# Softmax denominators by a transposing sum, reciprocals by way of DRAM, in a two-layer cross-attention kernel

## The chip, the cores and the metric

The kernel runs on one core of a Trainium2 chip. The metric is the device time of one execution in microseconds (us), the median of several runs. A second, profiled execution supplies the trace.

The engines are TensorE (PE in the rows, its weight loads PEld), VectorE (DVE), ScalarE (ACT), GpSimd (POOL) and SyncE (SP), which here only issues DMAs. Each engine works through its own instructions in order and waits on semaphores.

## The reference

Two cross-attention layers run one after the other on x (2 batches, 2048 queries, 512 channels) with one context (2 batches, 128 tokens, 1024 channels). Each layer is, with 16 heads of 64:

```
q = x @ Wq;  k = ctx @ Wk;  v = ctx @ Wv            (split into 16 heads)
logits = q k^T / 8 + col_bias                        (2048 x 128 for each head)
col_bias[:, tokens A] = -20 (1 - mask_A);  col_bias[:, tokens B] = -20 (1 - mask_B)
out = softmax(logits) v;  y = out @ Wo + bo + x
```

The softmax denominator is the sum of 128 exponentials for each head and query. It is the part that the change touches.

## The kernel before

**Tiling.** The 4096 rows (2 batches x 2048) form 8 chunks of 512 queries; two layers make 16 chunks. Heads go in pairs, 8 to a chunk, so there are 128 pairs, and a pair is one step k of the main loop (`for k in STEPS`, with ten more steps to drain it). Before the loop the kernel projects the keys and values of both layers (the first 130 us or so). Arithmetic near fp32 is had by splitting each fp32 tensor into a high and a low part (x_hi/x_lo, o_hi/o_lo, ...) and adding three matmuls for each product.

**One step.** All engines run the same loop over k, at different lags. On TensorE step k holds `logits_a(k+1)` (L473), `logits_b(k)` (L486), `probs_v(k-1)` (L506), in every fourth step `denominators` (L515), then half of `project_out` (L524), `turn_maxima(k+1)` (L496), the other half of `project_out`, and `project_q(k+3)` (L455).

**The maxima.** Softmax needs a maximum for each query. VectorE takes it over blocks of 32 tokens with its transposing reduction (`block_max`, L804), TensorE turns the small result (L496), VectorE reduces it again (`full_max`, L812), and SP copies it as one row into the operand qb (`max_row`, L372). `logits_b(k)` waits for that row (`mrow_in`), so a late row holds TensorE up.

**The denominators before.** The exponentials of a pair are probs[token, head, query]. ScalarE copies one half of the tokens across (`halves`, L694), GpSimd adds the other half to it (`folds`, L956), and after four pairs TensorE multiplies the four folded tiles with a 0/1 matrix into a 128 x 512 bank (`denominators`, L515). VectorE takes the reciprocal of the whole bank (L883). SP spreads one pair's reciprocals to 128 partitions, one DMA of 256 KB for each pair and step (`spread`, L386). VectorE multiplies the pair's output by them (`normalise`, L876), ScalarE takes its high part (L708) and GpSimd its low part (L963).

**What sets the order.** The order on every engine is written out by hand. SP's matters most here: in each step it issues the copies of the query operand (`dup_q`, L363 and L365), one `spread`, one `max_row`, then loads and stores. All of these stand in one queue; where SP waits for one, those behind it wait too. When the batch changes, at steps 28 and 32, 60 and 64, 92 and 96, SP also issues the nine DMAs of `load_k` (L280, L287) right behind `max_row`.

**Lags.** `normalise(k-6)`, ScalarE's `o_high(k-6)` and GpSimd's `o_low(k-6)` belong to step k; `project_out` of step k is u = k-10.

Of the kernel before, what the change touches and what calls it, by code (L numbers as in the profile page):

```python
# [12 lines left out]
P = 128  # L13
# [4 lines left out]
def two_cross_attentions(nc, xT, ctxT, masks, Wk, Wv, Wq0, Wq1, Wo, bo, idx, yT):  # L18
# [34 lines left out]
    sup_d = nc.dram_tensor("sup_d", (4, HW), F32, kind="Internal").ap()  # L53
    x1_d = nc.dram_tensor("x1_d", (C, ROWS), F32, kind="Internal").ap()

    with ExitStack() as ctx:
# [23 lines left out]
        fold = sb("fold", [P, 4, Q], F32)  # L80
# [5 lines left out]
        rec = sb("rec", [P, Q], F32)  # L86
        bc = sb("bc", [P, 2, Q], F32)
# [4 lines left out]
        ssel = sb("ssel", [P, 32], F32)  # L92
# [11 lines left out]
        v_s = [bc[:, :, :], fold[:, 2:4, :]]  # L104
        tok = rec
        ind = fold[:, 0:2, :].rearrange("p a n -> p (a n)")
# [4 lines left out]
        ints = fold[:, 2, :].bitcast(I32)  # L111
# [48 lines left out]
        half_done = sem("half_done")  # L160
        fold_done = sem("fold_done")
# [3 lines left out]
        bc_in = [sem(f"bc_in{i}") for i in range(2)]  # L165
        bcl_in = [sem(f"bcl_in{i}") for i in range(2)]
# [23 lines left out]
        BIAS_STEPS = 3 + 4 + 3 + 4  # L190
        DVE_CONSTS = BIAS_STEPS + LAYERS * (2 * NI + 2 + 2)
        POOL_CONSTS = 10
# [49 lines left out]
        def _(sp):  # L242
# [131 lines left out]

            def spread(k):
                i, n = k % 4, k // 4

                sp.wait_ge(rec_done, n + 1)
                if k < 2:
                    sp.wait_ge(v_out, 16 * B * LAYERS)  # L380
                if k >= LAST - 2:
                    dst, done = fold[:, k % 2, :], bcl_in[k % 2]
                else:
                    need(sp, on_done, k - 1)
                    dst, done = bc[:, k % 2, :], bc_in[k % 2]
                sp.dma_start(dst,  # L386
                             rec[32 * i:32 * i + 32, :].unsqueeze(1).to_broadcast([32, 4, Q])).then_inc(done, 16)
# [46 lines left out]
        def _(pe):  # L434
# [175 lines left out]
        def _(act):  # L610
# [109 lines left out]
            for k in STEPS:  # L720
# [8 lines left out]
                if ok(k):  # L729
                    halves(k)  # L730
# [273 lines left out]
```

## Time and profile before

| what | value |
|---|---|
| median of 3 runs | 1162.06 us (1160.9 to 1164.2) |
| the profiled execution's own time | 1166.67 us |
| its span | 1164.9 us |
| busy: PE / PEld / DVE / ACT / POOL | 97% / 67% / 68% / 58% / 48% |
| share of the chain that ended last | PE 89%, DMA 4%, DVE 2%, issue 2% |
| PE's clock | 0.9 to full in nearly all slices |

Busy time counts an engine as working while an instruction is in it. The chain is followed back from the last instruction to what released each step, so its shares say which engine set the end. Idle time of an engine that is not on the chain costs nothing.

### The profile page before, as it was taken

The page shows a single profiled execution, that of the slowest core. Times are in us where ns is not written, and L with a number is a line of the kernel's source. Part 1 is how long each engine was busy: PE and PEld are TensorE (multiplying, and loading weights), DVE is VectorE, ACT ScalarE, POOL GpSimd, SP SyncE. Part 2 cuts the span into 40 slices and gives each one's busy share as a digit, 9 for nine tenths or more (in the row PEclk, how much of TensorE's full clock was granted, in tenths as well). Part 3 has the DMA queues.
Part 4 walks back from the last instruction along what each step waited for, and adds up shares of the span by engine and source line. Part 5 has one row for each costly group of instructions (what it writes and reads, how often), then busy time and mean ns, then how long its engine had stood idle before and what let it go on. Part 6 is the DMA issues. An engine that isn't in the chain of part 4 may idle for free.

```text
span 1164.9 us, 16953 instructions
## 1 busy us (share of the span) xinstructions
PE 1126.1 (97%) x5056; PEld 784.0 (67%) x5056; DVE 793.4 (68%) x1098; ACT 680.6 (58%) x1166; POOL 560.7 (48%) x400
## 2 busy tenths in 40 slices
PE   6988989999999999999999999999999999999988
PEld 6886645766666666676666666667666666666657
DVE  7654587677676666767776776777676767667764
ACT  4443686656565566656665665656665656656551
POOL 2000355645545464555555466555454554655552
PEclk9998999999999999999999999999999999999999
DMA  7995455363555546364655655353546455453633
GB/s 254 310 273 170 139 126 133 78 153 77 150 140 132 136 98 155 68 168 98 187 142 145 169 129 145 82 156 84 148 121 176 104 121 127 98 146 79 159 74 100
DMA packets 94761, 161.66 MB, mean 139 GB/s; under 512 B 18512, under 2 KB 34000, under 8 KB 94672
## 3 DMA queue, kind: packets, MB, share of 16 engines
q1 hardware_dynamic: 93696, 158.42, 53.1%
q10 hardware_dynamic: 912, 2.12, 0.5%
q8 instruction: 43, 0.70, 0.2%
q14 instruction: 46, 0.38, 0.1%
q0 software_dynamic: 64, 0.03, 0.0%
HBM read 69.75 MB, written 23.13 MB: 80 GB/s over the span
## 4 chain that ended last, share of the span: by engine, by line
PE 89%; DMA 4%; DVE 2%; issue 2%; SPq 1%; ACT 1%; POOL 1%; DVEq 0%; ACTq 0%; POOLq 0%
PE bank L524 31%; PE bank L455 29%; PE bank L506 10%; PE bank L473 5%; PE bank L486 5%; PE bank L515 3%; PE bank L572 3%; PE bank L562 3%; DMA o_f<-Wk 2%; PE bank L496 1%; DMA qa<-qa 1%; SPq L287 1%; DMA v_d<-fold 1%; DVE o_lo L824 0%; DMA res<-Wk 0%
## 5 line engine op out<-in xcount | busy, mean ns | idle before, releaser
L956 POOL TENSOR_TENSOR fold<-fold,probs 64x512 f32<-64x512 f32 x256 | 380.9, 1488 | 535.5 <-ACT fold L694 517.1
L625 ACT CAST qa<-bank 64x512 fp32r<-64x512 f32 x256 | 148.7, 581 | 209.6 <-PE bank L455 206.5
L804 DVE TRANSPOSE_TENSOR_REDUCE mred<-bank 128x16 f32<-128x512 f32 x256 | 167.7, 693 | 145.5 <-PE bank L473 144.9
L524 PE MATMUL bank<-o_hi,wo_hi 128*128 128x512 f32 x512 | 224.0, 438 | 2.3 <-DVE res L891 1.8
L524 PE MATMUL bank<-o_lo,wo_hi 128*128 128x512 f32 x512 | 201.4, 393 | 0.0
L524 PE MATMUL bank<-o_hi,wo_lo 128*128 128x512 f32 x512 | 200.4, 391 | 0.0
L963 POOL TENSOR_TENSOR o_lo<-o_f,o_hi 128x512 fp32r<-128x512 f32 x128 | 170.6, 1333 | 27.9 <-ACT o_hi L708 10.6
L524 PEld LDWEIGHTS bank<-o_hi,wo_hi 128*128 128x128 f32 x512 | 96.1, 188 | 128.1 <-issue 74.6
L796 DVE TENSOR_TENSOR qb<-bank,qa 64x512 fp32r<-64x512 f32 x256 | 171.4, 669 | 14.2 <-ACT qa L625 9.9
L708 ACT CAST o_hi<-o_f 128x512 fp32r<-128x512 f32 x128 | 79.5, 621 | 155.8 <-DVE o_f L876 155.4
L694 ACT COPY fold<-probs 64x512 f32<-64x512 f32 x256 | 158.5, 619 | 10.5 <-PE bank L515 5.0
L455 PE MATMUL bank<-x_hi,wq_hi 128*128 128x512 f32 x512 | 141.1, 396 | 5.2 <-issue 5.1
L683 ACT ACTIVATE probs<-bank 128x512 f32<-128x512 f32 x256 | 138.9, 595 | 10.7 <-PE bank L486 7.3
L506 PE MATMUL bank<-probs,v 128*64 128x512 f32 x512 | 139.0, 621 | 0.0
L455 PE MATMUL bank<-x_lo,wq_hi 128*128 128x512 f32 x512 | 138.5, 392 | 0.1
L455 PE MATMUL bank<-x_hi,wq_lo 128*128 128x512 f32 x512 | 138.5, 393 | 0.0
L876 DVE TENSOR_TENSOR o_f<-o_f,bc 128x512 f32<-128x512 f32 x126 | 130.7, 1037 | 0.5 <-DMA bc<-rec 0.5
L883 DVE RECIPROCAL rec<-bank 128x512 f32<-128x512 f32 x32 | 107.4, 3357 | 22.2 <-DMA bc<-rec 21.6
L455 PEld LDWEIGHTS bank<-x_hi,wq_hi 128*128 128x128 f32 x512 | 95.9, 189 | 27.3 <-issue 5.7
L455 PEld LDWEIGHTS bank<-x_hi,wq_lo 128*128 128x128 f32 x512 | 97.1, 190 | 21.2
L455 PEld LDWEIGHTS bank<-x_lo,wq_hi 128*128 128x128 f32 x512 | 97.1, 190 | 21.0 <-DVE x_lo L789 0.6
L524 PEld LDWEIGHTS bank<-o_lo,wo_hi 128*128 128x128 f32 x512 | 96.1, 188 | 22.5
(86 smaller groups left out, 1200.2 us busy)
## 6 DMA issues: line engine op xcount, KB each, us to landing
bc<-rec SPq DMA_DIRECT2D x126, 256.0 KB, 3.6
qa<-qa SPq DMA_DIRECT2D x128, 128.0 KB, 2.2
qb<-qa SPq DMA_DIRECT2D x128, 128.0 KB, 2.3
x_f<-x_d SPq DMA_DIRECT2D x36, 256.0 KB, 3.2
x_f<-xT SPq DMA_DIRECT2D x32, 256.0 KB, 3.3
res<-xT SPq DMA_DIRECT2D x32, 256.0 KB, 3.6
x_d<-res SPq DMA_DIRECT2D x32, 256.0 KB, 3.4
res<-x_d SPq DMA_DIRECT2D x28, 256.0 KB, 3.4
```

The lines of the kernel that those rows point to most:

```text
L455: mm = pe.matmul(q_bank(k)[:, :], wt[:, i, t, :], xx[:, t, :], start=(n == 0), stop=(n == 3 * XT - 1))
L506: mm = pe.matmul(pv_ps[h * D:(h + 1) * D, :], v[:, hd * D:(hd + 1) * D], probs[:, k % 2, h, :], start=True, stop=True)
L524: mm = pe.matmul(out_bank(u)[:, :], wt[:, hf, t, kk, :], oo[:, 4 * hf + kk, :], start=(kk == 0 and n == 0), stop=(kk == 3 and n == 2))
L625: nc.scalar.copy(qa[0:D, buf, h, :], q_bank(k)[h * D:(h + 1) * D, :]).then_inc(qhi_done, 1)
L683: nc.scalar.activation(probs[:, k % 2, h, :], lg_ps[k % 2][h][:, :], ACT.Exp).then_inc(p_done, 1)
L694: nc.scalar.copy(fold[h * D:(h + 1) * D, k % 4, :], probs[(1 - h) * D:(2 - h) * D, k % 2, h, :])\
L796: nc.vector.tensor_tensor(qb[0:D, buf, h, :], q_bank(k)[h * D:(h + 1) * D, :], qa[0:D, buf, h, :], ALU.subtract).then_inc(qlo_done, 1)
L804: nc.vector.tensor_reduce(mred[:, buf, 16 * h:16 * h + 16], lg_ps[buf][h][:, :].rearrange("p (b q) -> p b q", q=32), AX_X, ALU.max, apply_ ...
L876: nc.vector.tensor_tensor(o_f[:, k % OBUF, :], o_f[:, k % OBUF, :], by, ALU.mult).then_inc(on_done, 1)
L883: nc.vector.reciprocal(rec[:, :], sum_ps[:, :]).then_inc(rec_done, 1)
L956: nc.gpsimd.tensor_tensor(fold[at, k % 4, :], fold[at, k % 4, :], probs[at, k % 2, h, :], ALU.add).then_inc(fold_done, 1)
L963: nc.gpsimd.tensor_tensor(o_lo[:, i, :], o_f[:, k % OBUF, :], o_hi[:, i, :], ALU.subtract).then_inc(o_done, 1)
```

## The change

The four pairs' denominators are now summed by VectorE: its transposing reduction is applied to probs itself, two instructions for each pair (`sums`), and leaves partial sums over 32 tokens in a 128 x 128 tile `dsum`. One matmul with a 0/1 matrix `comb` of 32 columns adds the four partial sums and gives a 128 x 32 result, of which VectorE takes the reciprocal. SP writes it into a DRAM tensor `rows_d` with four DMAs (`rows_of`), so that each head's 512 reciprocals lie there as one row, four times over, and `spread` reads it back from there to 128 partitions. `bc` has four buffers instead of two. `normalise` moves from VectorE to GpSimd; `folds` and `halves` are gone. `rows_of` stands at the end of every fourth step; the spreads of its four pairs follow in the next three steps, two in the first of them.

```diff
+    rows_d = nc.dram_tensor("rows_d", (2, 8, 4, Q), F32, kind="Internal").ap()
...
+            def rows_of(n):
+
+                sp.wait_ge(rec_done, n + 1)
+                for i in range(4):
+                    need(sp, bc_in[i], 16 * (n - 1))
+                for r in range(4):
+                    sp.dma_start(rows_d[n % 2, :, r, :], rec[:, :]).then_inc(row_in, 16)
+
             def spread(k):
                 i, n = k % 4, k // 4
 
-                sp.wait_ge(rec_done, n + 1)
-                if k < 2:
+                if k < 4:
                     sp.wait_ge(v_out, 16 * B * LAYERS)
-                if k >= LAST - 2:
-                    dst, done = fold[:, k % 2, :], bcl_in[k % 2]
-                else:
-                    need(sp, on_done, k - 1)
-                    dst, done = bc[:, k % 2, :], bc_in[k % 2]
-                sp.dma_start(dst,
-                             rec[32 * i:32 * i + 32, :].unsqueeze(1).to_broadcast([32, 4, Q])).then_inc(done, 16)
+                sp.wait_ge(row_in, 64 * (n + 1))
+                need(sp, on_done, k - 3)
+                sp.dma_start(bc[:, i, :], rows_d[n % 2, 2 * i:2 * i + 2, :, :].rearrange("h r q -> (h r) q")
+                             .unsqueeze(1).to_broadcast([8, 16, Q]))\
+                  .then_inc(bc_in[i], 16)
...
-                if 0 <= k - NORM + 1 < LAST - 4:
-                    spread(k - NORM + 1)
-                if k == LAST:
-                    for j in range(LAST - 4, LAST):
-                        spread(j)
+                if k % 4 == 1 and ok(k - 5):
+                    spread(k - 5)
+                    spread(k - 4)
+                if k % 4 > 1 and ok(k - 4):
+                    spread(k - 4)
...
+                if k > 0 and k <= LAST and k % 4 == 0:
+                    rows_of(k // 4 - 1)
...
             def denominators(n):
 
-                pe.wait_ge(fold_done, 8 * n + 8)
+                pe.wait_ge(ds_done, 8 * n + 8)
                 need(pe, rec_done, n)
-                for j in range(4):
-                    mm = pe.matmul(sum_ps[32 * j:32 * j + 32, :], ssel[:, :], fold[:, j, :], start=True, stop=True)
-                mm.then_inc(sum_done, 1)
+                pe.matmul(sum_ps[:, 0:32], dsum[:, n % 2, :], comb[:, :], start=True, stop=True).then_inc(sum_done, 1)
...
-            def halves(k):
...
-            def normalise(k):
-                if k >= LAST - 2:
-                    dve.wait_ge(bcl_in[k % 2], 16)
-                    by = fold[:, k % 2, :]
-                else:
-                    dve.wait_ge(bc_in[k % 2], 16 * (k // 2 + 1))
-                    by = bc[:, k % 2, :]
-                dve.wait_ge(oun_done, k + 1)
-                nc.vector.tensor_tensor(o_f[:, k % OBUF, :], o_f[:, k % OBUF, :], by, ALU.mult).then_inc(on_done, 1)
+            def sums(k):
+                need(dve, sum_done, k // 4 - 1)
+                for h in range(2):
+                    dve.wait_ge(p_done, 2 * k + h + 1)
+                    nc.vector.tensor_reduce(dsum[:, k // 4 % 2, 32 * (k % 4) + 16 * h:32 * (k % 4) + 16 * h + 16],
+                                            probs[:, k % 2, h, :].rearrange("p (b q) -> p b q", q=32), AX_X, ALU.add,
+                                            apply_transpose=True).then_inc(ds_done, 1)
 
             def reciprocals(n):
                 dve.wait_ge(sum_done, n + 1)
 
-                for b in range(2):
-                    need(dve, bc_in[b], 16 * 2 * n)
-                nc.vector.reciprocal(rec[:, :], sum_ps[:, :]).then_inc(rec_done, 1)
+                need(dve, row_in, 64 * n)
+                nc.vector.reciprocal(rec[:, :], sum_ps[:, 0:32]).then_inc(rec_done, 1)
...
-            def folds(k):
...
+            def normalise(k):
+                pool.wait_ge(bc_in[k % 4], 16 * (k // 4 + 1))
+                pool.wait_ge(oun_done, k + 1)
+                nc.gpsimd.tensor_tensor(o_f[:, k % OBUF, :], o_f[:, k % OBUF, :], bc[:, k % 4, :], ALU.mult).then_inc(on_done, 1)
...
             for k in STEPS:
-                if ok(k):
-                    folds(k)
                 if ok(k - NORM):
+                    normalise(k - NORM)
                     o_low(k - NORM)
```

SP's queue before, steps 28 and 29 (the first change of batch): from `max_row(29)` to `max_row(30)`.

```order
L372 DMA qb<-mrow 1x32x32
L280 DMA ka<-ext_d 32x8x128
L287 DMA ka<-kh_d 64x4x128 x2
L287 DMA ka<-kl_d 32x4x128 x2
L287 DMA kb<-kh_d 64x4x128 x2
L287 DMA kb<-kl_d 32x4x128 x2
L363 DMA qa<-qa 32x1024
L365 DMA qb<-qa 32x1024
L386 DMA bc<-rec 128x1x512
L372 DMA qb<-mrow 1x32x32
```

The same place in the changed kernel (lines here are one higher; L382 is `rows_of`, L391 `spread`):

```order
L373 DMA qb<-mrow 1x32x32
L281 DMA ka<-ext_d 32x8x128
L288 DMA ka<-kh_d 64x4x128 x2
L288 DMA ka<-kl_d 32x4x128 x2
L288 DMA kb<-kh_d 64x4x128 x2
L288 DMA kb<-kl_d 32x4x128 x2
L382 DMA rows_d<-rec 8x16x32 x4
L364 DMA qa<-qa 32x1024
L366 DMA qb<-qa 32x1024
L391 DMA bc<-rows_d 128x1x512 x2
L373 DMA qb<-mrow 1x32x32
```

Between the two rows of maxima there are now four DMAs to `rows_d` and one more spread, and the two spreads wait for the four to have landed.

VectorE before, one step with a reciprocal (step 72, which also splits a slice of weights, L902, and adds an output tile, L896):

```order
L804 TENSOR_REDUCE mred<-bank 128x16 x2
L796 TENSOR_TENSOR qb<-bank,qa 64x512 x2
L812 TENSOR_REDUCE mrow<-bank 32x32
L876 TENSOR_TENSOR o_f<-o_f,bc 128x512
L883 RECIPROCAL rec<-bank 128x512
L902 TENSOR_TENSOR wo_lo<-w_st,wo_hi 128x512
L896 TENSOR_TENSOR res<-bank,res 128x512
```

And in the changed kernel (L868 is `sums`, L876 now the reciprocal):

```order
L800 TENSOR_REDUCE mred<-bank 128x16 x2
L792 TENSOR_TENSOR qb<-bank,qa 64x512 x2
L808 TENSOR_REDUCE mrow<-bank 32x32
L868 TENSOR_REDUCE dsum<-probs 128x16 x2
L876 RECIPROCAL rec<-bank 128x32
L895 TENSOR_TENSOR wo_lo<-w_st,wo_hi 128x512
L889 TENSOR_TENSOR res<-bank,res 128x512
```

The multiplication has left VectorE, two reductions stand in its place, and the reciprocal covers 32 columns instead of 512.

## Rows read from the trace of the kernel before

**Rows 1.** Groups of instructions; busy us, mean ns of one, idle before and releaser.
```profile
L956 POOL TENSOR_TENSOR fold<-fold,probs 64x512 f32<-64x512 f32 x256 | 380.9, 1488 | 535.5 <-ACT fold L694 517.1
L963 POOL TENSOR_TENSOR o_lo<-o_f,o_hi 128x512 fp32r<-128x512 f32 x128 | 170.6, 1333 | 27.9 <-ACT o_hi L708 10.6
L804 DVE TRANSPOSE_TENSOR_REDUCE mred<-bank 128x16 f32<-128x512 f32 x256 | 167.7, 693 | 145.5 <-PE bank L473 144.9
L876 DVE TENSOR_TENSOR o_f<-o_f,bc 128x512 f32<-128x512 f32 x126 | 130.7, 1037 | 0.5 <-DMA bc<-rec 0.5
L883 DVE RECIPROCAL rec<-bank 128x512 f32<-128x512 f32 x32 | 107.4, 3357 | 22.2 <-DMA bc<-rec 21.6 <-PE bank L515 0.6
L708 ACT CAST o_hi<-o_f 128x512 fp32r<-128x512 f32 x128 | 79.5, 621 | 155.8 <-DVE o_f L876 155.4
L524 PEld LDWEIGHTS bank<-o_hi,wo_lo 128*128 128x128 f32 x512 | 96.9, 189 | 12.3
L515 PE MATMUL bank<-fold,ssel 128*32 128x512 f32 x256 | 34.1, 605 | 0.7 <-POOL fold L956 0.7
```

**Rows 2.** Stretches: length, busy us of each engine (x instructions), clock, DMA, GB/s.
```profile
129.21:185.14 55.93, 50.19 (x206) 29.89 (x206) 44.02 (x63) 44.72 (x79) 32.74 (x23) 0.97 0.56 138
160.00:1120.00 960.00, 948.50 (x4134) 641.25 (x4133) 676.43 (x942) 587.49 (x1032) 516.86 (x360) 1.00 0.52 128
```

**Rows 3.** Chain, an ordinary stretch: start us, us, what.
```profile
525.21 1.01 PE bank L506 x4
526.22 1.00 PE bank L515 x8
...
528.80 0.11 PE bank L496
...
533.93 1.01 PE bank L506 x4
```

**Rows 4.** SP's queue at the first change of batch: start us, us, line.
```profile
333.36 0.53 SPq L372 DMA_DIRECT2D qb<-mrow  x1
...
338.33 1.08 SPq L287 DMA_DIRECT2D kb<-kl_d  x2
339.51 0.57 SPq L363 DMA_DIRECT2D qa<-qa  x1
...
340.81 0.62 SPq L386 DMA_DIRECT2D bc<-rec  x1
341.52 0.55 SPq L372 DMA_DIRECT2D qb<-mrow  x1
```

**Rows 5.** Issues in 341.5 to 342: KB each, us to landing.
```profile
qb<-mrow SPq DMA_DIRECT2D x1, 4.0 KB, 3.2
```

**Rows 6.** Chain behind it.
```profile
345.32 0.45 PE bank L486 x2
```

**Rows 7.** Time to landing of all 128 maxima rows (L372).
```profile
DMA to landing us min/median/max: 1.6/2.4/4.0
```

**Rows 8.** Issues of the whole run, the spread.
```profile
bc<-rec SPq DMA_DIRECT2D x126, 256.0 KB, 3.6
```

**Rows 9.** SP's queue at the second load of that change of batch.
```profile
375.46 0.55 SPq L372 DMA_DIRECT2D qb<-mrow  x1
```

**Rows 10.** Chain behind it.
```profile
379.57 1.13 PE bank L486 x2
```

**Rows 11.** SP's queue in an ordinary step.
```profile
534.28 0.52 SPq L363 DMA_DIRECT2D qa<-qa  x1
...
537.57 0.53 SPq L372 DMA_DIRECT2D qb<-mrow  x1
```

**Rows 12.** TensorE in the first steps of the loop, with its wait.
```profile
180.48 0.27 PE L496 MATMUL bank<-ident,mred 128*32 128x128 f32 x1 [2.74 <-DVE mred L804]
```

**Rows 13.** Chain at the end.
```profile
1118.72 2.52 issue
...
1134.16 27.46 PE bank L524 x120
```

More of the change, by code:

```diff
@@ L78, in two_cross_attentions @@
         probs = sb("probs", [P, 2, 2, Q], F32)
-        fold = sb("fold", [P, 4, Q], F32)
+        bc = sb("bc", [P, 4, Q], F32)
         o_f = sb("o_f", [P, OBUF, Q], F32)
@@ L85, in two_cross_attentions @@
         w_st = sb("w_st", [P, WBUF, 4, P], F32)
-        rec = sb("rec", [P, Q], F32)
-        bc = sb("bc", [P, 2, Q], F32)
+        tok = sb("tok", [P, T], F32)
+        v_st = sb("v_st", [P, 2, Q], F32)
+        dsum = sb("dsum", [P, 2, P], F32)
+        rec = sb("rec", [P, 32], F32)
         mred = sb("mred", [P, 2, 32], F32)
@@ L103, in two_cross_attentions @@
         k_lo = [probs[:, m // 2, m % 2, :] for m in range(4)]
-        v_s = [bc[:, :, :], fold[:, 2:4, :]]
-        tok = rec
-        ind = fold[:, 0:2, :].rearrange("p a n -> p (a n)")
+        v_s = [v_st[:, :, :], bc[:, 2:4, :]]
+        ind = bc[:, 0:2, :].rearrange("p a n -> p (a n)")
         ind_a, ind_b, ind_n = (ind[:, i * T:(i + 1) * T] for i in range(3))
@@ L110, in two_cross_attentions @@
         row_s = ind[:, 3 * T + 64:3 * T + 128]
-        ints = fold[:, 2, :].bitcast(I32)
+        ints = bc[:, 2, :].bitcast(I32)
         ext = o_f[:, 4, 0:LAYERS * T].rearrange("p (l t) -> p l t", l=LAYERS)
@@ L164, in two_cross_attentions @@
         rec_done = sem("rec_done")
-        bc_in = [sem(f"bc_in{i}") for i in range(2)]
-        bcl_in = [sem(f"bcl_in{i}") for i in range(2)]
+        row_in = sem("row_in")
+        bc_in = [sem(f"bc_in{i}") for i in range(4)]
         on_done = sem("on_done")
@@ L683, in exps @@
                     nc.scalar.activation(probs[:, k % 2, h, :], lg_ps[k % 2][h][:, :], ACT.Exp).then_inc(p_done, 1)
-            def halves(k):
-                if k % 4 == 0:
-                    need(act, sum_done, k // 4)
-                if k == 2:
-                    act.wait_ge(v_out, 16 * B * LAYERS)
-                for h in range(2):
-                    act.wait_ge(p_done, 2 * k + h + 1)
-                    nc.scalar.copy(fold[h * D:(h + 1) * D, k % 4, :], probs[(1 - h) * D:(2 - h) * D, k % 2, h, :])\
-                      .then_inc(half_done, 1)
             def copy_o(k):
@@ L765, in tables @@
                 link(nc.vector.tensor_scalar(ident[:, :], tok[:, 0:P], row_s[:, 0:1], None, ALU.is_equal))
+                link(nc.vector.tensor_tensor(comb[:, :], ident[:, 0:32], ident[:, 32:64], ALU.add))
+                for n in (64, 96):
+                    link(nc.vector.tensor_tensor(comb[:, :], comb[:, :], ident[:, n:n + 32], ALU.add))
                 for n, lo in enumerate((EXT, EXT + 2)):
@@ L912, in _ @@
                     split_x(k // PAIRS + 1)
-                if ok(k - NORM):
-                    normalise(k - NORM)
+                if ok(k):
+                    sums(k)
                 if k > 0 and k <= LAST and k % 4 == 0:
```

36 lines of the change are left out of this document (9 added, 27 removed).

## The prediction

> **What bounds the kernel now.** I read the stretches first, then the chain, the groups, and SP's queue. From 160 to 1120 us TensorE is busy 948.5 of 960 us at full clock, VectorE 676, ScalarE 587, GpSimd 517 [rows 2]. In the chain an ordinary step is nothing but TensorE's own instructions, and only every fourth step has the denominators, 1.00 us more: from one `probs_v` to the next across them it is 533.93 - 525.21 = 8.72 us, so 7.72 without [rows 3]. So what leaves VectorE, ScalarE or GpSimd is worth nothing there. What counts is TensorE's own time, and whatever makes it wait. Two places already make it wait: the loop's first steps, where VectorE is late (one wait of 2.74 us for L804) [rows 12], and the changes of batch, where SP's queue is full. There the chain leaves TensorE and goes through SP's DMAs. A wait of 2.52 us near the end, again for the row of maxima, stays as it is [rows 13].
>
> **1. The denominators' matmuls.** Four matmuls of 512 columns in two passes each go, 1.00 us a group [rows 3]. At step k the denominators also wait for the last `sums`, not for the fold. One matmul with a 128 x 128 stationary tile and 32 moving columns comes, also fp32 in two passes. No row shows one. Below it lies the maxima's turn, 0.11 us for one pass of 128 columns with a narrow load [rows 3]. Above it lie three exposed loads of 0.189 us (both passes and the next matmul's) [rows 1], some 0.6 us with the little streaming. I take 0.35, nearer to two loads half hidden. Saved 32 x 0.65 = 20.8 us, with ends of 32 x 0.4 = 12.8 and 32 x 0.89 = 28.5.
>
> The weight load of 128 columns takes 0.189 us in the row [rows 1]. The Trainium skill (TensorE: Matmul & The Clock Gate, LDWEIGHTS) reckons columns / 1.2 in ns, 107 here; by an estimate from it the group would cost about 0.25 us and the saving be 24 us. The trace's duration is kept.
>
> **2. The changes of batch.** This is the price. `logits_b(k)` needs `max_row(k)`. At step 28 `max_row(29)` goes out at 333.36, `load_k`'s nine DMAs fill SP until 339.4, then come two `dup_q`, one spread and `max_row(30)` at 341.52, which lands 3.2 us later, at 344.7 [rows 4, 5]. TensorE wants it at 345.32 [rows 6]: 0.6 us to spare. Now four `rows_of` DMAs stand behind `load_k`, at 0.5 to 0.6 us of issue each (the row of maxima takes 0.55) [rows 4], 2.2 in all, and a second spread, 0.65. That alone puts `max_row(30)` 2.9 later. Then the first spread waits for the last of the four to land. That one goes out 1.2 us of `dup_q` plus its own 0.55 before the spread could; a small DMA lands in 1.6 to 4.0 us, median 2.4 [rows 7], so the wait adds 0 to 1.5 us. The row's own flight behind two spreads of 256 KB may grow by 0.5. TensorE stalls 2.9 + 0.6 + 0.3 - 0.6 = 3.2 us (1.9 to 4.3). At step 32 the row of maxima is already what TensorE waits for: issued at 375.46, at most 4.0 in flight, used at 379.57 [rows 7, 9, 10]. Nothing is to spare, so 3.8 us (2.5 to 5.3). What is queued behind the wait: `max_row`, then loads of x, v and the mask rows; only the first is urgent. Three of each: 3 x 3.2 + 3 x 3.8 = 21 us, ends 13 and 29.
>
> A time to land of 2.4 us for a tiny DMA is the median row [rows 7]. The Trainium skill (DMA: Bandwidth & Descriptors, on where the fixed cost goes) puts about 2.0 us on every DMA, mostly the write receipt, heaviest towards HBM, which is where `rows_d` lies; by its 2.0 the stalls would shrink by at most 0.4 each, by a heavier receipt they grow. No row of this kernel shows a write to DRAM of 128-byte pieces.
>
> **3. The same queue in ordinary groups.** There SP has room. In the step after the denominators `dup_q` goes out at 534.28 and `max_row` at 537.57 [rows 11]; shifted by the 0.65 saved, two spreads follow `dup_q` and end at about 536.1, when the maximum is ready too. The row then lands behind the second spread, which needs some 3.6 us [rows 8], at 539.5 to 540.3; TensorE's `logits_b` comes at about 540.5 (it starts 0.45 before `probs_v`: 533.93 - 0.45 + 7.72 - 0.65). So mostly no stall. Where loads of x, y and the residual stand ahead of `rows_of` (half the groups) it may be a few tenths. I take 2 us in all, ends 0 and 13 (26 groups at 0.5).
>
> **4. The loop's start.** Until the first output projection a step of TensorE is short: 7.72 less one unit of 2.75 (27.46 us for ten) [rows 13], about 5.0 us. Nine steps take 55.9 us, in which VectorE is busy 44.0 [rows 2]; with two groups 9 x 5.0 + 2 = 47 would do. The excess of 9 us is VectorE's: two reciprocals of 3.36 us, the split of x, the slices. Now a reciprocal of 32 columns costs 3357 x 32 / 512 = 210 ns plus a fixed part, some 0.27 us; two `sums` come to each step at the price of the same reduction from PSUM, 0.69 us [rows 1]; the multiplication goes. That is about 5 us of VectorE in each step, just TensorE's pace. But here steps are short for SP: `max_row(6)` and `max_row(10)` stand behind the landing of the rows and two spreads, about 3 us of stall each. So some 52.7 us remain of 55.9; without the 1.3 already counted for two groups, 1.9 of it. I take -3, ends -6 and +2, since the split's delay overlaps the first stall.
>
> **5. The tail.** Behind the last denominators TensorE has 27.46 us of projections without a wait [rows 13]. That is 2.75 us a unit. The last four pairs must be normalised before unit 124, six units later, and their parts are needed up to 18.5 us after. Now: reciprocal 0.4, four issues to 2.7, landing at 4.5, spread to 8.1. GpSimd then does both the product and the low part, 1.29 each on an idle machine (mean 1.33) [rows 1], with ScalarE's 0.62 [rows 1] and 0.2 of handing over between: 3.4 us a pair, 8.1 + 4 x 3.4 = 21.8. Stall 3.3. The wait of 0.7 for the last fold goes [rows 1]. Net +2.6, ends -0.7 and +6.
>
> **At nothing.** VectorE in the body: 676 - 238 + 186 = 624 of 960 us, under TensorE's time; if `sums` cost 1.0 instead of 0.69 it would be 700, still hidden. `sums(k-1)` follows the maxima's second reduction, so by TensorE's 7.72 us step it ends about 5.5 us into step k-1, some 4 us before the denominators that want it. GpSimd: -381, +171. ScalarE loses the copies. Exponentials now wait for `sums` two steps back, long done.
>
> **Sum.** -20.8 + 21 + 2 - 3 + 2.6 = +1.8 us. On the profiled execution's own 1166.67 that is 1168.5; it was 4.6 above the median of 1162.06, so I set 1164 against the median.
>
> **Rivals.**
> - *A, every group stalls.* The two spreads, now out of DRAM, push the row of maxima past its use in all groups. For it: only about 0.5 us of slack by item 3, and rows of maxima in flight for 4.0 us [rows 7]. Against: landings of 1.7 to 2.8 us are the rule in quiet steps. It decides from a landing of 540.5. At 0.8 us for each of 26 groups it adds 20.8 - 2: 1183 us, slower.
> - *B, the changes of batch hardly cost.* The four DMAs issue in 0.35 us and the rows land before `dup_q` ends: the stalls halve, 1164 - 11 = 1153, and with a cheap matmul 1148. Against: the count of DMAs in the queue is fixed.
> - *C, VectorE bounds.* Reductions out of SBUF take over 1.0 us, because GpSimd works on SBUF at the same time: L876's mean of 1037 ns [rows 1] suggests such meetings. It would cost 9 x 0.6 at the start and a little after the splits, 1171. Against: the reduction reads one tensor, and GpSimd is busy less.
>
> **How the numbers follow.** Forecast 0.60, with 1155 to 1173 as its own range (roots of the squared half-widths, 8, 8, 6, 4, 3, cut to what is likely together). A 0.17, B 0.15, C 0.08. Within 0.3% means within 3.5 us, about what runs can tell from none: 1158.6 to 1165.5. In the forecast's own case faster 0.27, same 0.37, slower 0.36. With B faster, A slower, C mostly slower: faster 0.16 + 0.15 + 0.01 = 0.32, same 0.22 + 0.03 = 0.25, slower 0.22 + 0.17 + 0.04 = 0.43. The range is 1149 to 1180.
>
> **What would show it.** In the chain of the changed kernel the denominators stand at about 0.35 us. `logits_b` shows waits of 3 to 4 us at six places, the steps behind 28, 32, 60, 64, 92 and 96, each with a `max_row` issued right behind two spreads. Ordinary groups take 8.72 - 0.65 us. `sums` stand near 0.69 us, and L939 and L944 near 1.3. The last units show one wait of about 3 us for the low part. A wait of TensorE for the maxima in most groups means A; no gap at the six places means B and a time near 1150; a denominators' matmul of 0.6 us or more puts the time at 1172.

## The result, and the profile after

The changed kernel takes 1216.6 us (median of 4 runs, 1213.4 to 1218.3) where the kernel before takes 1163.1 (1160.9 to 1164.2): a ratio of 1.046 (95% interval 1.043 to 1.049). It is 4.6% slower. The forecast was 1164 with a range to 1180, so both miss.

The page of the changed kernel, its busy times, the granted clock in 40 slices, and the shares of the chain:

```profile
PE 1125.2 (93%) x4864; PEld 791.2 (65%) x4864; DVE 732.8 (60%) x1229; ACT 510.9 (42%) x910; POOL 346.8 (29%) x269
PEclk9998998999998999999998999999998999999899
PE 84%; issue 6%; DMA 4%; SPq 3%; DVE 1%; POOL 1%; ACT 0%; POOLq 0%; ACTq 0%; DVEq 0%
```

GpSimd and ScalarE have given up a good part of their work, and it bought nothing. "issue" and DMA now hold a tenth of the chain, and six slices of 40 show a clock below nine tenths. Next, the groups of instructions of the changed kernel that answer to [rows 1] (busy us, mean ns of one, idle before and its releaser), and under them TensorE's waits (line, waited for: us in total, times, longest):

```profile
L944 POOL TENSOR_TENSOR o_lo<-o_f,o_hi 128x512 fp32r<-128x512 f32 x128 | 175.3, 1369 | 641.0 <-ACT o_hi L702 641.0
L939 POOL TENSOR_TENSOR o_f<-o_f,bc 128x512 f32<-128x512 f32 x128 | 167.1, 1306 | 188.1 <-DMA bc<-rows_d 188.1
L868 DVE TRANSPOSE_TENSOR_REDUCE dsum<-probs 128x16 f32<-128x512 f32 x256 | 164.1, 673 | 1.5 <-ACT probs L689 1.3
L522 PE MATMUL bank<-comb,dsum 128*128 128x32 f32 x64 | 13.1, 286 | 0.0
```

```profile
PE bank L494 <- issue: 52.3, 24, 4.7
PE bank L481 <- DMA qa<-qa: 13.1, 5, 3.7
```

The computing parts cost what was expected of them. The 52.3 us are new (4.2 of them at the end, where the kernel before waited as well): 24 times TensorE stands before L494, the second half of the logits, which reads the row of maxima that SP writes into `qb` at L373. The stretches of the changed kernel (length, busy us of each engine with instructions, clock, DMA share, GB/s), cut at the same steps as [rows 2]: the first nine steps, steps 10 to 124, and the end:

```profile
125.39:179.96 54.57, 48.19 (x194) 29.12 (x193) 45.57 (x77) 34.19 (x63) 11.63 (x8) 0.97 0.51 137
179.96:1158.28 978.32, 922.31 (x3854) 632.97 (x3854) 594.80 (x1021) 411.33 (x760) 304.65 (x231) 0.97 0.43 124
1158.28:1216.20 57.92, 47.50 (x187) 33.42 (x185) 17.52 (x28) 11.82 (x21) 21.56 (x17) 0.94 0.25 80
```

The same stretches of the kernel before:

```profile
184.94:1113.10 928.16, 922.12 (x4028) 624.96 (x4027) 650.46 (x906) 565.22 (x992) 496.75 (x345) 1.00 0.52 128
1113.10:1164.90 51.80, 44.60 (x193) 31.49 (x191) 27.29 (x33) 15.85 (x27) 20.28 (x15) 1.00 0.34 87
```

The 51.3 us between the spans (1216.2 - 1164.9) divide into -3.7 before the first step (125.39 against 129.04), -1.3 in the first nine steps (54.57 against 55.90, the stretch from 129.04 to 184.94), +50.2 in the body and +6.1 at the end. TensorE's busy time in the body is the same in both (922): its lighter denominators are paid back in matmuls that run at a lower clock, and everything else is idle time.

To sort the body I took every step's length less 7.725 us, the length of an undisturbed step without denominators, and less the denominators' own price (1.0 before, 0.23 after). The rest is that step's excess. The 12 steps at the changes of batch (29, 30, 33, 34 and the like) hold 46.6 us of it, where the kernel before has 8.0. The other 103 hold 36.7, where it had 2.8. Of that 33.0 lie in steps 10, 14, 18, ...: those with k % 4 = 2, whose row of maxima SP issues right behind two spreads. So there are two losses of about the same size, +38.6 and +33.9, against a saving of 29 x 0.77 = 22.3. Not all of the second belongs to ordinary groups: step 10 alone, still part of the loop's start, holds 6.1 of it, and in step 121 the 3.8 are a wait for the duplicate of q (L481).

An ordinary group of the changed kernel, in the chain (start us, us, what):

```profile
502.40 1.01 PE bank L514 x4
503.41 0.34 PE bank L522 x2
...
509.89 0.45 PE bank L494 x2
...
517.62 2.30 issue
519.92 1.03 PE bank L494 x2
520.95 1.91 PE bank L514 x4
```

The denominators stand at 0.34, as forecast. Then, at step 50, TensorE waits 2.30 us, and behind the wait `logits_b` takes 1.03 where the same two matmuls took 0.45 a step earlier, and `probs_v` 1.91 where it took 1.01. SP's queue tells where the row is in that time, still the changed kernel (start us, us of issue, line):

```profile
507.47 2.55 SPq L382 DMA_DIRECT2D rows_d<-rec  x4
...
511.98 1.37 SPq L391 DMA_DIRECT2D bc<-rows_d  x2
513.46 0.56 SPq L373 DMA_DIRECT2D qb<-mrow  x1
```

And its issues between 513.4 and 513.5 (KB, us to landing):

```profile
qb<-mrow SPq DMA_DIRECT2D x1, 4.0 KB, 6.4
```

SP is not late: the row goes out at 513.46, 4 us before TensorE wants it at 517.62. It is in flight for 6.4 us. In the kernel before, the rows of maxima in the same 22 steps land after 2.0 us (median; of all 128, [rows 7]: 2.4, at most 4.0); in the changed kernel after 4.7. The question for the experiments was what holds a 4 KB DMA for 4.7 us.

### The profile page after: what moved, and what is told of

Same layout as the page of the kernel before. It is cut to its first block, busy times and chain, and to the rows that moved or that the text cites. A ratio compares the mean times of both kernels' runs of the same rounds, so it can differ in the third digit from the quotient of the medians.

```text
span 1216.2 us, 16213 instructions
## 1 busy us (share of the span) xinstructions
PE 1125.2 (93%) x4864; PEld 791.2 (65%) x4864; DVE 732.8 (60%) x1229; ACT 510.9 (42%) x910; POOL 346.8 (29%) x269
## 3 DMA queue, kind: packets, MB, share of 16 engines
q1 hardware_dynamic: 110080, 160.52, 45.4%
## 4 chain that ended last, share of the span: by engine, by line
PE 84%; issue 6%; DMA 4%; SPq 3%; DVE 1%; POOL 1%; ACT 0%; POOLq 0%; ACTq 0%; DVEq 0%
PE bank L530 29%; PE bank L463 27%; PE bank L514 11%; PE bank L494 5%; PE bank L481 5%; PE bank L578 3%; PE bank L568 2%; DMA qa<-qa 2%; PE bank L504 1%; SPq L382 1%; SPq L288 1%; DMA o_f<-Wk 1%; PE bank L522 1%; DMA v_d<-bc 1%; POOL o_f L939 0%
## 5 line engine op out<-in xcount | busy, mean ns | idle before, releaser
L944 POOL TENSOR_TENSOR o_lo<-o_f,o_hi 128x512 fp32r<-128x512 f32 x128 | 175.3, 1369 | 641.0 <-ACT o_hi L702 641.0
L530 PE MATMUL bank<-o_hi,wo_hi 128*128 128x512 f32 x512 | 229.1, 447 | 3.0 <-POOL o_lo L944 3.0
L939 POOL TENSOR_TENSOR o_f<-o_f,bc 128x512 f32<-128x512 f32 x128 | 167.1, 1306 | 188.1 <-DMA bc<-rows_d 188.1
L530 PE MATMUL bank<-o_lo,wo_hi 128*128 128x512 f32 x512 | 204.4, 399 | 0.0
L530 PE MATMUL bank<-o_hi,wo_lo 128*128 128x512 f32 x512 | 204.2, 399 | 0.0
L868 DVE TRANSPOSE_TENSOR_REDUCE dsum<-probs 128x16 f32<-128x512 f32 x256 | 164.1, 673 | 1.5 <-ACT probs L689 1.3
L514 PE MATMUL bank<-probs,v 128*64 128x512 f32 x512 | 147.7, 657 | 0.0
L494 PE MATMUL bank<-qb,kb 128*128 128x512 f32 x256 | 85.2, 415 | 52.7 <-issue 52.3
L808 DVE TENSOR_REDUCE mrow<-bank 32x32 fp32r<-32x128 f32 x128 | 35.7, 279 | 132.4 <-PE bank L504 132.1
L530 PEld LDWEIGHTS bank<-o_hi,wo_lo 128*128 128x128 f32 x512 | 100.0, 195 | 12.3
```

What stands on the lines that cost most here:

```text
L494: pe.matmul(lg_ps[buf][h][:, :], kb[:, 2 * i + h, :], qb[:, buf, h, :], start=False, stop=True, skip_group_check=True).then_inc(lg_done, 1)
L514: mm = pe.matmul(pv_ps[h * D:(h + 1) * D, :], v[:, hd * D:(hd + 1) * D], probs[:, k % 2, h, :], start=True, stop=True)
L530: mm = pe.matmul(out_bank(u)[:, :], wt[:, hf, t, kk, :], oo[:, 4 * hf + kk, :], start=(kk == 0 and n == 0), stop=(kk == 3 and n == 2))
L868: nc.vector.tensor_reduce(dsum[:, k // 4 % 2, 32 * (k % 4) + 16 * h:32 * (k % 4) + 16 * h + 16], probs[:, k % 2, h, :].rearrange("p (b q) ...
L939: nc.gpsimd.tensor_tensor(o_f[:, k % OBUF, :], o_f[:, k % OBUF, :], bc[:, k % 4, :], ALU.mult).then_inc(on_done, 1)
L944: nc.gpsimd.tensor_tensor(o_lo[:, i, :], o_f[:, k % OBUF, :], o_hi[:, i, :], ALU.subtract).then_inc(o_done, 1)
```

## The experiments

Each run lists its ratio to the kernel before, timed in the same session, with its 95% interval. Four sessions gave 1163.6, 1164.8, 1165.0 and 1161.4 us for that kernel. "Excess" is the sum defined above, and "landing" the median flight of the row of maxima in the 22 ordinary steps with k % 4 = 2. Both come from each kernel's one profiled execution.

### 1. Is it the place behind the two spreads?

```
                 if ok(k + 1):
                     max_row(k + 1)          # moved up, ahead of:
                 if k % 4 == 1 and ok(k - 5):
                     spread(k - 5)
                     spread(k - 4)
```

> The changed kernel with one edit: in SP's queue the row of maxima (max_row) goes out ahead of the spreads of its step instead of behind them. Theory F (flight behind the spreads): the stalls of logits_b in ordinary groups come from the row flying 4 to 5.6 us behind two spreads out of DRAM; ahead of them it should land in 1.7 to 2.6 us, the 36.7 us lost in ordinary steps should shrink to under 4, and of the 46.6 us at the changes of batch some 20 to 30 should go, so about 1150 to 1165 us. Rival W (the writes): the four DMAs of 128-byte pieces to rows_d slow the whole queue; then the row stays late wherever it stands, and the time stays above 1195.

Measured: 1149.2 us, ratio 0.989 (0.986 to 0.993), just below what theory F said (1150 to 1165). Landing 2.0; excess 16.5 at the changes of batch, 5.8 elsewhere (under 4 forecast). TensorE's waits in this run:

```profile
PE bank L481 <- DMA qa<-qa: 10.5, 7, 2.8
PE bank L494 <- issue: 2.9, 6, 0.8
```

The wait at L494 goes from 52.3 to 2.9. Everything that the change adds is still there, the four writes and both spreads included. So 67 us (1216.6 to 1149.2) hang on nothing but what stands ahead of the row in one queue. The writes to DRAM as such are not the cause. What is left is a smaller wait for the duplicates of q (L481) at the changes of batch.

The second edit keeps the old place, but issues one spread in each step:

```
-                if k % 4 == 1 and ok(k - 5):
-                    spread(k - 5)
-                    spread(k - 4)
-                if k % 4 > 1 and ok(k - 4):
-                    spread(k - 4)
+                if ok(k - 5):
+                    spread(k - 5)
```

> The changed kernel with one spread in each step (the one of pair k-5), still ahead of the row of maxima. Theory F2 (two in a row): with one ahead the row goes out 0.65 us earlier and flies about 3 us, ordinary steps lose under 6 us, about 1180 us; the changes of batch gain only 0.65 to 1.5 us each. Theory F1 (DRAM source): one spread from DRAM still makes it 4 us or so, and now in all four steps of a group, so the loss stays or grows, 1210 or more. Rival W: unchanged at 1217.

Measured: 1174.2 us, ratio 1.008 (1.006 to 1.010). Landing 2.7; excess 33.9 at the changes of batch and 9.9 elsewhere (F2 said under 6). One spread ahead of the row costs little in an ordinary step; two cost it its slack. But the kernel before too had one 256 KB spread ahead of every row, and its rows landed in 2.0. So the spread itself seemed to have become worse.

### 2. What is bad about the new spread?

The old one read SBUF, the new one reads DRAM. The next edit keeps all of the change's traffic and waits, but lets the spread read 32 rows of SBUF, which are not the reciprocals:

```
-    sp.dma_start(bc[:, i, :], rows_d[n % 2, 2 * i:2 * i + 2, :, :].rearrange("h r q -> (h r) q")
-                 .unsqueeze(1).to_broadcast([8, 16, Q]))
+    sp.dma_start(bc[:, i, :], v_st[0:32, 0, :].unsqueeze(1).to_broadcast([32, 4, Q]))
```

> The changed kernel with the spreads read from a tile in SBUF (32 partitions, four copies each, the shape of the kernel before) instead of rows_d; the tile does not hold the reciprocals, the rows are still written and waited for. Theory F1 (reading from DRAM lengthens the flight): rows of maxima behind two spreads land in about 3.5 us, ordinary steps lose under 10 us instead of 36.7, about 1185 us. Rival F2 (two spreads in a row, whatever their source): landing stays at 4 to 5.6, time within 6 us of 1217. Rival W (writes): also unchanged.

Measured: 1186.2 us, ratio 1.020 (1.017 to 1.023). Landing 3.8; excess 37.3 and 14.2. Time and landing fitted theory F1 (1185 us, 3.5), the excess elsewhere did not quite (under 10), and I took it for "SBUF is the better source". I had changed two things, the memory and the shape. Then fewer copies in DRAM, with one write instead of four:

```
-                for r in range(4):
-                    sp.dma_start(rows_d[n % 2, :, r, :], rec[:, :]).then_inc(row_in, 16)
+                sp.dma_start(rows_d[n % 2, :, 0, :], rec[:, :]).then_inc(row_in, 16)
...
+                sp.dma_start(bc[:, i, :], rows_d[n % 2, 2 * i:2 * i + 2, 0, :]
+                             .unsqueeze(1).to_broadcast([2, 64, Q]))
```

> The changed kernel with each head's row written once to rows_d (one DMA instead of four) and spread from two rows to 64 partitions each. Theory F: SP is freed of three issues of 0.65 us, worth 2 us at each of the six changes of batch (12 us) and 1.3 us in the tail, ordinary steps unchanged: about 1200 us. Rival W: the ordinary stalls go too, about 1165. A third way: more partitions read the same 2 KB of DRAM, the spreads fly longer, and the ordinary stalls grow.

Measured: 1564.6 us, ratio 1.345 (1.341 to 1.350). Landing 11.6; excess 80.4 and 322.6. Theory F had said 1200. There are three DMAs fewer in each group, and it is 348 us slower than the change; of the three expectations only the third way, which had no number, fits. TensorE's waits in this run begin with

```profile
PE bank L493 <- issue: 328.4, 67, 11.4
```

which is most of the loss, and this is how GpSimd and, under it, SP stand in one step of it:

```profile
555.03 1.26 POOL L938 TENSOR_TENSOR o_f<-o_f,bc 128x512 f32<-128x512 f32 x1 [5.37 <-DMA bc<-rows_d]
...
547.47 1.21 SPq L390 DMA_DIRECT2D bc<-rows_d  x2
```

Two spreads issued from 547.47 keep GpSimd waiting until 555.03, some 7.6 us. In [rows 8] one spread of the same 256 KB takes 3.6.

Two readings were open. Theory S: a DRAM row of 2 KB that is read many times over is slow (16 times in the change, 64 times here). Theory E: the form of the source decides on how many of the 16 DMA engines the spread runs, 8 in the change, 2 here. At this point I held E only in a narrower form, rival K below: that the two-row source alone was split badly. Two runs were to separate the readings, one with distinct rows of DRAM as the source,

```
+    sp.dma_start(bc[:, i, :], xT[0:P, 0:Q])
```

> The changed kernel with the spreads read from 128 different rows of the input in DRAM, 2 KB each, so no row is read twice; the products are not the reference's, and the rows are still written and waited for. Theory S (the same bytes: sixteen reads of one 2 KB row are what lengthens the flight): rows of maxima behind two such spreads land in 3.5 to 3.9 us as with the source in SBUF, about 1186 us or a little less. Rival D (any read from DRAM is that slow): landing stays near 4.7, time near 1217.

and one with two copies of each row, two writes, and the source `[4, 32, Q]`:

> The changed kernel with each head's row written twice instead of four times and read by 32 partitions for each copy. Theory S: the flight grows with the readers of one row; between 4.7 us (16 readers) and 11.6 (64 readers) for the row of maxima behind two spreads I expect 6 to 8 us, and a time of 1290 to 1360 us. Rival K (the two-row pattern with one copy was slow for its shape alone, split badly over the DMA engines): 1210 to 1225, as the pattern is an ordinary one again.

Measured: distinct rows 1170.8 us, ratio 1.006 (1.004 to 1.008), landing 2.9, excess 37.1 and 12.1. Two copies 1314.7 us, ratio 1.129 (1.125 to 1.132), landing 7.0, excess 58.7 and 115.6. With two copies it came out as S had it; with distinct rows it was faster than S had said (about 1186 us, landing 3.5 to 3.9). S was still not shown: halving the copies doubles the readings of a row and halves the source's outermost dimension (8 to 4) in one edit. In the run with distinct rows that dimension was 128. What parts the two is a source of distinct rows whose outermost dimension is 8:

```
+    sp.dma_start(bc[:, i, :], xT[0:256, 0:Q].rearrange("(a b) q -> a b q", b=32)[:, 0:16, :])
```

> The changed kernel with spreads from 128 different rows of the input in DRAM, as in the experiment with distinct rows, but taken as 8 blocks of 16 rows with a gap between blocks, so that the source's outermost dimension is 8 as in the changed kernel's spread (there it was 128). The products are not the reference's. The Trainium skill (DMA: Bandwidth & Descriptors, How many engines) says that a DMA is split over the largest number up to 16 that divides the outermost dimension of both sides. Theory E (the number of DMA engines is what differed: 8 for the changed kernel, 4 and 2 with two copies and one, 16 from SBUF and with distinct rows): rows of maxima behind two spreads land in 4.5 to 5 us again, 1205 to 1220 us, and queue q1 carries 110080 packets, 8 fewer for each spread than the 111104 with distinct rows. Rival S (many reads of the same 2 KB): no row is read twice, so landing stays at 2.9 and the time at 1171.

Measured: 1220.8 us, ratio 1.050 (1.047 to 1.052). Landing 4.5; excess 49.3 and 28.3. TensorE's waits for the row of maxima, in this run and, under it, in the one with distinct rows in one dimension of 128:

```profile
PE bank L493 <- issue: 51.5, 28, 4.9
PE bank L493 <- issue: 18.0, 13, 2.6
```

No row is read twice in either, and with 8 slices it waits as long for the row as the change does (52.3). So many readings of one row are not what made the row of maxima late; S falls, E holds. The sums do not match in every part: the excess outside the changes of batch is 28.3 where the change has 36.7, and the loop's first nine steps take 60.9 us where the change takes 54.6. What makes those two differences was not tried. The queue's packets say the same as the waits, in one line from each page (packets, MB, share of 16 engines). The changed kernel:

```profile
q1 hardware_dynamic: 110080, 160.52, 45.4%
```

Distinct rows in one dimension of 128:

```profile
q1 hardware_dynamic: 111104, 160.53, 47.3%
```

Two copies show 100864 packets, written once 96256.

Take one more packet for each engine that a DMA runs on. Then 128 spreads on 16 engines instead of 8 give 128 x 8 = 1024 more: 111104 - 110080. Two copies drop 64 writes of 128 + 8 packets and 128 x 4 closing ones: 110080 - 8704 - 512 = 100864. One write drops 96 x 136 and 128 x 6: 96256. All three are exact. So is the kernel before: without the 128 writes and with its spreads on 16 engines it should have 110080 - 128 x 136 + 128 x 8 = 93696 packets, and its page has 93696. Its 256 KB spreads ran on 16 engines, the change's on 8. The run with distinct rows in eight slices shows 110080 again, like the change. The run that read SBUF as `[32, 4, Q]` shows 111104.

The Trainium skill has the rule that stands behind this (DMA: Bandwidth & Descriptors, "Why a DMA increments its semaphore by 16 and not by 1", the paragraph on how many engines): the transfer takes the largest count of at most 16 that divides the outermost dimension above 1 of both access patterns. The packet counts here agree with it, with 16, 8, 4 and 2.

| source of the spread | engines | landing, us | time, us |
|---|---|---|---|
| SBUF, `[32, 4, Q]` | 16 | 3.8 | 1186.2 |
| DRAM, distinct rows | 16 | 2.9 | 1170.8 |
| DRAM, distinct rows in 8 slices | 8 | 4.5 | 1220.8 |
| DRAM, `[8, 16, Q]` (the change) | 8 | 4.7 | 1216.6 |
| DRAM, `[4, 32, Q]` | 4 | 7.0 | 1314.7 |
| DRAM, `[2, 64, Q]` | 2 | 11.6 | 1564.6 |

### 3. The changes of batch

With the row first, 16.5 us of excess were left there. The next kernel adds a split of `load_k`: its nine DMAs go out in two steps instead of one.

```
-                        if s == 4:
-                            load_k(c + 1, 0)
+                        if s in (4, 5):
+                            load_k(c + 1, 0, (s - 4,))      # ka at 4, kb at 5
...
-                    if s == 0:
-                        load_k(c, 1)
+                    if s in (0, 1):
+                        load_k(c, 1, (s,))
```

> The kernel with the row of maxima ahead of the spreads, and the nine DMAs of load_k at each change of batch dealt to two steps (five and four). Theory Q (what is left at the changes, 16.5 us, is dup_q held back by SP's queue, 16 issues of 0.6 us in a step of 7.7): 10 to 15 of these go, so about 1136 to 1141 us. Rival B (it is the DMA engines' bandwidth, the same bytes in the same place): under 4 us gained, 1146 or more.

Measured: 1155.4 us, ratio 0.992 (0.989 to 0.995), against 0.989 (0.986 to 0.993) without the split: no gain. Theory Q missed by 14 us. Rival B's "1146 or more" holds as a number, but the trace gives another reason than bandwidth. Excess 15.6 at the changes of batch and 15.6 elsewhere. Its chain at step 35 shows where the time went:

```profile
373.16 4.55 issue
377.71 1.19 PE bank L483 x2
```

Now the first half of the logits waits, and behind 4.55 us of idling the two matmuls of L483 take 1.19 where they otherwise take 0.45. Its issues between 370.4 and 371.2 (KB, us to landing):

```profile
qa<-qa SPq DMA_DIRECT2D x1, 128.0 KB, 7.1
```

The duplicate of q goes out at 370.49 and lands at 377.6. Ahead of it in the queue stand the second part of K, V and the residual, the former put by the split into the step in which `load_v` already was. So a later kernel deals them one step apart (ka, kb and v at s = 1, 2, 3 and at 5, 6, 7). The tail came first, on top of the kernel with the split ("the kernel before in this call" in the next lines):

```
+                if LAST - 4 <= k - NORM < LAST:
+                    normalise_last(k - NORM)      # VectorE, not GpSimd
```

> As the kernel before in this call, with the last four pairs' products on VectorE instead of GpSimd. Theory T (the tail's stall is GpSimd doing product and low part in turn, 3.3 us a pair): the stall of 3 to 4 us ends, so 3 us less than the kernel before in this call, 1134 to 1138. Rival: the spreads' landing or VectorE's additions set it, and nothing changes.

Measured: 1147.6 us, ratio 0.987 (0.980 to 0.993). The forecast of 1134 to 1138 counted on a gain from the split that did not come; against the 1155.4 us it stands on, the gain is 7.8 us by the medians, with overlapping intervals. In its chain the last projections run through without a wait:

```profile
1117.43 27.34 PE bank L532 x120
```

From the last denominators to the end of the matmuls that is 27.3 us; in the kernel it stands on it was 32.4, and with the row first alone 30.6. So T holds for the tail, with 5.1 us where 3 were forecast.

> The kernel with the row of maxima first and the last products on VectorE, with load_k dealt otherwise: the first five DMAs one step after rows_of, the last four two steps after, the values a step later still, so that no step holds more than 14 DMA issues. In the first dealing the step of the two spreads held 13 issues and a wait, and dup_q one step later was late instead. Theory Q (SP's queue, counted by issues for each step): the 28 us of excess in that kernel's steps shrink to 8 to 14, about 1132 to 1138 us. Rival B (bandwidth of the DMA engines or the spreads' wait): within 4 us of that kernel's 1147.6.

Measured: 1143.7 us, ratio 0.982 (0.979 to 0.985), above the forecast of 1132 to 1138. It is 3.9 us below the 1147.6 of the kernel ahead of it, which is still inside what rival B allowed, and the intervals overlap, so the times alone do not decide. The excess does in part: 7.6 at the changes of batch (14.3 in the kernel ahead of it), as Q had it, but 15.3 elsewhere (13.6), of which 7.2 in steps 121 and 122 alone. The same dealing put into the kernel before, to see what of it belongs to the change:

> The kernel before with the same dealing of load_k and nothing else. By theory Q its 8.0 us lost at the changes of batch go nearly all: 1155 to 1158 us. By rival B it stays at 1163. It also says how much of the last kernel's gain is the dealing and how much the denominators.

Measured: 1158.7 us, ratio 0.993 (0.991 to 0.995), just above what Q said. Excess 0.9 at the changes of batch, where it was 8.0, but 10.9 elsewhere, where it was 2.8, in two or three single waits. So 0.7% of what follows could be had without the change.

### 4. All of it together, with spreads on 16 engines

One write of the rows, and each pair's spread as two DMAs, one for each head, whose outermost dimension above 1 is 64:

```
+                for h in range(2):
+                    j = 2 * i + h
+                    sp.dma_start(bc[h * D:(h + 1) * D, i, :],
+                                 rows_d[n % 2, j:j + 1, 0, :].unsqueeze(1).to_broadcast([1, D, Q])).then_inc(bc_in[i], 16)
```

> The best kernel so far (row of maxima first, loads dealt, last products on VectorE) with one write to rows_d for a group instead of four, and each pair's spread as two DMAs, one for a head, whose outermost dimension is 64 on both sides; each 2 KB row in DRAM is now read 64 times. Theory E: all 16 engines serve them, the spreads are short, SP has 9 issues for a group instead of 8, and the time is 1134 to 1144 us. Rival S: as in the experiment that wrote the rows once, the same row read 64 times makes every spread take over 7 us and the queue with it: over 1250 us.

Measured: 1129.3 us (1128.1 to 1132.6), ratio 0.972 (0.970 to 0.975): 2.8% faster than the kernel before, and better than forecast. Landing 1.7; excess 5.6 and 2.9. From its page, the busy times, the clock, the queue and the spreads (KB each, us to landing):

```profile
PE 1098.0 (97%) x4864; PEld 784.7 (69%) x4864; DVE 733.3 (65%) x1233; ACT 509.7 (45%) x910; POOL 341.6 (30%) x265
PEclk9998999999999999999999999999999999999999
...
q1 hardware_dynamic: 100096, 158.96, 50.1%
...
bc<-rows_d SPq DMA_DIRECT2D x256, 128.0 KB, 3.2
```

It reads each 2 KB row of DRAM 64 times, as the kernel of 1564.6 us does, on 16 engines instead of 2. By the packets: 110080 less 96 x 136 for the writes, plus 128 x (64 + 64 + 16 + 16 - 136) for the spreads, is 100096. One slice of 40 is left below nine tenths of the clock, near the start. One write instead of four came in the same edit, so the 1% against the kernel of 1143.7 us is not divided between the two. The wide spread alone, in the changed kernel with its order left, was not run.

## Why the prediction was wrong

**Item 3, ordinary groups, is the step that failed.** It said: "The row then lands behind the second spread, which needs some 3.6 us [rows 8], at 539.5 to 540.3; TensorE's `logits_b` comes at about 540.5", so 2 us in all. Measured: +33.9, some 24 without steps 10 and 121. It took a spread's flight from a row in which spreads run on 16 engines, and charged the second one nothing for the first. On 8 engines each carries twice the bytes, and with two spreads in front the row lands 4.7 us after its issue in the median, up to 7.4. The spread itself grew less where nothing else was in the queue: the first of the four at the end takes 4.16 us (chain below), where 3.6 was assumed. At step 50 SP issued the row 4.2 us ahead of its use, where the forecast had 4.4 (540.5 - 536.1); the flight was the term that was wrong.

Rival A named this mechanism (every group stalls) and priced it at 0.8 us a group, 1183 us, with a chance of 0.17. Its direction was right. Its size was not: the 22 ordinary steps from 14 on that follow two spreads hold 26.9 us of excess, 1.2 each and unevenly (4.1 at step 50), and it left the changes of batch at 21, where step 62 alone has 6.5. It stopped 33 us short. The argument against it, landings of 1.7 to 2.8, came from rows behind one wide spread. The slack of 0.5 us that I had worked out should itself have given A more weight.

**Item 2, the changes of batch, had the mechanism but not the size.** Forecast +21, measured +38.6. The queue was much as forecast (first change of batch, SP of the changed kernel):

```profile
339.13 2.54 SPq L382 DMA_DIRECT2D rows_d<-rec  x4
...
343.12 1.38 SPq L391 DMA_DIRECT2D bc<-rows_d  x2
344.60 0.56 SPq L373 DMA_DIRECT2D qb<-mrow  x1
```

The four writes issue in 2.54 (2.2 forecast), and the row goes out 11.67 us after the one before it (332.93), where it took 8.16 [rows 4]: 3.5 us later (2.9 forecast). Inside the loop the spreads show no wait for the landing of the writes: that term, 0 to 1.5 each, was nought. The term that was mis-sized is "the row's own flight behind two spreads of 256 KB may grow by 0.5": the row landed after 4.9 us, where it took 3.2 before [rows 5].

At the second load of each change (steps 32, 64, 96) a wait was missing from the sum. The forecast had the row of maxima alone; TensorE waits twice, first for the duplicate of q, which SP issues behind the nine loads and the four writes:

```profile
384.82 0.73 PE L481 MATMUL bank<-qa,ka 128*128 128x512 f32 x2 [2.82 <-DMA qa<-qa]
388.80 1.19 PE L494 MATMUL bank<-qb,kb 128*128 128x512 f32 x2 [3.24 <-issue]
```

The three waits for q are 2.8, 3.2 and 2.2 us, where the kernel before had 1.4, 0.6 and none. By the excess the three first loads cost +17.7 (9.6 forecast) and the three second ones +20.9 (11.4 forecast).

And a term was missing altogether, the clock. TensorE around the wait at the first change, in the changed kernel:

```profile
349.56 1.20 PE L494 MATMUL bank<-qb,kb 128*128 128x512 f32 x2 [4.65 <-issue]
350.68 1.97 PE L514 MATMUL bank<-probs,v 128*64 128x512 f32 x4
```

And two of its stretches, the 3 us behind the wait and what follows:

```profile
349.56:352.55 2.99, 2.99 (x6) 0.77 (x6) 1.38 (x2) 1.08 (x2) 0.00 (x0) 0.50 0.21 49
352.60:358.40 5.80, 5.80 (x27) 4.73 (x26) 2.08 (x4) 1.11 (x2) 2.55 (x2) 0.98 0.16 49
```

Having idled for 4.65 us, TensorE is granted 0.50 of its clock, 1.2 GHz, for the next 3 us, and the six matmuls there take twice their time: some 1.5 us on top of the wait. It does not follow every wait alike: behind 2.16 us at step 6 the clock stands at 0.50 for 3.1 us, behind 2.15 us at step 8 it stands at 1.00. Of the 83.3 us of excess in the body, 56.9 are waits by the profile (43.8 before L494, 13.1 before L481); the rest, some 20 to 26, is mostly this. That fits the busy time, which stayed at 922 us although the lighter denominators save 22. The trace of before showed it already: in [rows 10] the two matmuls of L486 stand at 1.13 and in [rows 6] at 0.45. I quoted both rows and did not ask why they differ.

**Item 1, the denominators, was right.** 0.34 us for the one matmul, 0.35 forecast. The unit behind it gains another 0.11, so a group saves 0.77 and the whole 24.6, not 20.8.

**Item 4, the loop's start:** -1.3 in nine steps, -3 forecast, within its ends. Its own working gave -1.9, and the 52.7 us in it are not the sum of the terms beside it (47 - 1.3 + 2 x 3 = 51.7). I had put about 3 us on each of the rows of maxima of steps 6 and 10. TensorE waited 2.16 us for the row at step 6 and 2.15 at step 8; at step 10, which the sums here count in the body, it waited 1.23 for the duplicate of q and 3.59 for the row.

**Item 5, the tail:** +6.1, +2.6 forecast, its upper end. The 21.8 us from the last denominators to the last low part are 21.7 in the chain (1180.46 to 1202.14). What is left is the wait for the row, which the forecast let stand at 2.52 and which is 3.41, and matmuls that take longer behind the waits. In the chain, spread, product, handing over and low part of the first pair:

```profile
1184.63 4.16 DMA bc<-rows_d
1188.85 1.30 POOL o_f L939
1190.15 0.75 issue
...
1190.94 1.29 POOL o_lo L944
```

The spread has 3.6 in the sum, the handing over to ScalarE and back is 0.75 where the sum has 0.82.

**At nothing, and the other rivals.** The reductions out of SBUF take 673 ns, less than those out of PSUM (693), so C falls. VectorE's and GpSimd's loads in the body are as worked out and hide. B (cheap writes) had one thing right, that the rows land in time. It was wrong on the issue of the writes (2.54 us for the four, 0.6 each, where it said 0.35) and on the stalls.

With sizes as measured, the forecast's own sum reads -24.6 + 38.6 + 33.9 - 1.3 + 6.1; with 0.77 x 29 in the body instead of all 32 groups, and the 3.7 us by which the loop began earlier, it is the 51.3 of the spans. The earlier start was no item; the starts of later kernels with the same prologue vary between 125.6 and 128.3 us, so no more than part of it can be the change.

## What to carry to other kernels

When a DMA's source or target is laid out anew, look at the outermost dimension of both patterns, not at the bytes: with distinct rows, 8 instead of 16 there cost 50 us (1220.8 against 1170.8), and TensorE paid for it through the small urgent DMA behind the large ones in the queue. Put the small DMA that TensorE waits for ahead of the large ones of its step; here that was worth 67 us (1216.6 to 1149.2) with every DMA of the change still there. And look at what stands behind a wait of TensorE as well as at its length: the low clock there cost up to 1.5 us a time, and the trace of before shows it wherever the same matmul stands at two durations.

## What the hardware showed that I had not expected

- The fewer DMA engines two 256 KB spreads run on, the later the 4 KB row behind them lands: in 2.9, 4.7, 7.0 and 11.6 us behind spreads from DRAM on 16, 8, 4 and 2.
- Reading the same 2 KB of DRAM 64 times over did not stand in the way of the fastest kernel, where 16 engines do it: its 128 KB spreads land in 3.2 us, the 256 KB spreads of distinct rows in 3.1. What the repeated reading costs by itself was not measured.
- At the same 16 engines, distinct rows from DRAM were the better source (landing 2.9, 1170.8 us) than 32 rows of SBUF read four times each (3.8, 1186.2 us). Why was not tried.
- After a wait of 4.65 us TensorE's granted clock stood at 0.50 for 3 us, after one of 2.15 us at 1.00.
